# A graph layer with linear attention and experts on one core: heads in halves of the matrix array, another order of folds, masks, banks and results

## The chip, the cores and the metric

One core of a Trainium2 chip runs the kernel. The metric is device time in microseconds of one execution. TensorE (PE in the rows) multiplies, VectorE (DVE) and ScalarE (ACT) work on elements, GpSimd (POOL) makes constants, small copies and gathers, SyncE (SP) issues most transfers. A matrix product keeps one operand in the array (the "weights", loaded by a record of PEld) and streams the other through it (a record of PE); the result falls into one of eight banks of PSUM.

## The reference

1250 nodes of width 512 with 40,000 edges pass through a layer norm, a graph layer and a linear-attention mixer, whose results are added, and then through a layer norm and a feed-forward part with a shared and eight routed output projections. Cut to what matters here:

```python
xn = layernorm(x)
agg = segment_sum(xn[src], dst) / max(count, 1)
gnn = relu(layernorm(xn @ w_self.T + agg @ w_neigh.T + bias))
q, k, v = split(xn @ w_qkv)                     # 8 heads of 64
q_phi, k_phi = elu(q @ proj_mat) + 1, elu(k @ proj_mat) + 1
kv = einsum('nhf,nhd->hfd', k_phi, v)           # one 64x64 matrix for each head
z  = 1 / einsum('nhf,hf->nh', q_phi, k_phi.sum(0))
x  = x + gnn + einsum('nhf,hfd,nh->nhd', q_phi, kv, z) @ w_proj + b_proj
f  = layernorm(x)
h_shared, h_expert = swiglu(f @ shared_in_w.T), swiglu(f @ expert_in_w.T)
routed = cnt @ expert_out_bias
for e in range(8):                              # top 2 of the 4 experts of one group
    routed += comb[:, e] * (h_expert @ expert_out_weight[e].T)
out = x + h_shared @ shared_out_w.T + shared_out_b + routed
```

## The kernel before

The nodes are ten tiles of 125 rows. Every engine has its own list of instructions, written out by hand in the order in which it runs; engines wait for each other by semaphores. Nothing reorders the lists, so an instruction that waits holds back all that stands behind it on its engine.

**Numbers in two halves.** A product in full precision is three half-precision products: `split3` (L1272 in the rows) multiplies high by high, high by low and low by high parts. Weights come as 1 MB units of 32-bit numbers into staging buffers (SP), ACT's `unit` casts the high half (L411) and DVE's `unit` then takes the low half (L710), two instructions each for one unit of 128x2048 halves and two units at a time in the expert part.

**The start.** `WARM` multiplies constants 13 times (L1351). `fold` (L1295) multiplies a piece of the key weights by the block-diagonal projection `projbd`, which eight transfers of `proj_mat` fill; `wp_high` and `wp_low` take its result apart. `turn_x` (L1289) transposes a tile of normalised rows, `xT_high` and `xT_low` take it apart. `rows_high` (ACT L422) and `rows_low` (POOL L328) keep the same rows untransposed for the edges. `keys_mm` and `values_mm` use `split3`; `key_phi` (ACT) and `key_sum` (DVE) apply the feature map. After its own share of that, DVE works on the edge list (from L804 on): ranges, `extras_masks` (L883), one-hot matrices.

**Edges.** `count` (L1302) multiplies one-hot matrices into a block of an adjacency matrix, `spread` (L1309, L1314) multiplies such a block by the node rows, and ACT copies the block's sum out of bank 4 (L508) before the next block may write there. Two small products, L1409 and L1410, sum the masks of left-over edges; the number of left-over items is read into a register at the end (`items`), and a loop with that bound follows.

**Heads.** `kvacc` (L1327) adds up the state of a pair of heads: 128 key features by 128 value columns and a column of ones, in 32-bit numbers; of each 128x128 result only the two diagonal 64x64 quarters are of use. DVE copies these out of two banks into the zeroed block-diagonal `kvbd` (L986, L987). `att` (PE L1482) multiplies the query features of a pair of heads by `kvbd`, 128 deep, with two columns of sums at its end; DVE divides.

**Experts.** Routing sorts the tokens by expert into passes of 128 rows; which pass belongs to which expert is known only at run time. DVE writes nine borders as integers (`etab`, L1191), and each engine reads eight of them into registers (PE L1615, ACT L667, DVE L1233), ahead of eight loops of unknown length. In a pass PE transposes the next pass's gathered rows (`turn`, L1611) and multiplies this one's (24 matrix products, L1272). ACT copies the last product's result (`result`: L677, then the transfer to memory L679) and casts the high half of the next rows (`high`, L672); DVE casts their low half (L1242). After an expert's last pass, at what is called a border here, ACT and DVE cast the next two weight units (`late_units`):

```python
for e in range(EXP):                                  # ACT
    with act.Fori(0 if e == 0 else starts[e - 1], ends[e]) as i:
        result(i)
        high(i + 1)
    for u in late_units(e):
        unit(u)
result(total)
```

`late_units` are two for experts 0 to 5 and none after. DVE's loop holds the cast alone, with the same units behind it, and PE's loop waits at a pass's start for both casts of that pass's rows.

## Time and profile before

| | |
|---|---|
| runs shown | 784.39, 780.72, 781.32 us, median 781.32 us |
| the profiled execution | 779.41 us, its span 777.6 us |
| mean granted clock of TensorE | 0.98 of 2.4 GHz |
| PE, PEld busy | 734.0 us (94%), 456.4 us (59%) |
| DVE, ACT, POOL busy | 409.9 us (53%), 262.7 us (34%), 168.0 us (22%) |
| matrix products on PE | 4217 records |

The span reaches from the first to the last instruction that the profile counts; the execution is 1.8 us longer. Shares of busy time are means over the whole span. A timeline row gives the start, the duration, the instruction, how many records were put together, and in brackets the idle time ahead of it with what ended it ("<-issue": nothing that the profile shows). The granted clock stands as a share of 2.4 GHz, so that 0.5 is the lower of TensorE's two levels, 1.2 GHz.

### The profile page before, as it was taken

Reading aid. Unit: us, or ns where it says so; the run is one execution under the profiler, and the core shown is the slowest. Engines: PE = TensorE matmul, PEld = TensorE weight load, DVE = VectorE, ACT = ScalarE, POOL = GpSimd, SP = SyncE. Lnnn points to the kernel's source line nnn. Section 1 sums busy time; section 2 is a strip of 40 time slices with the busy share of each in tenths; the row PEclk is TensorE's granted clock in tenths of the full one; section 3 lists DMA queues with packets and bytes.
Section 4 is the critical chain, followed back from the end, with each engine's and each line's share of the span. In section 5 each row is a group of like instructions: output and inputs, shape, how many; then the busy total and the mean of one; then the engine's idle time right before and its main releaser. Section 6 shows DMA issues by size and latency. Waiting matters only on the chain.

```text
span 777.6 us, 11923 instructions
## 1 busy us (share of the span) xinstructions
PE 734.0 (94%) x4217; PEld 456.4 (59%) x4217; DVE 409.9 (53%) x809; ACT 262.7 (34%) x387; POOL 168.0 (22%) x167
## 2 busy tenths in 40 slices
PE   4998999998799999999999999999889999999998
PEld 4664777775457755656575654445745555555554
DVE  4877987795457766696435442222146434421154
ACT  2761222222255223236534213333345524422000
POOL 3320000000006000002222224444612222211462
PEclk9999999999999999999999999999969999999999
DMA  9200002000004114001234320111367866333674
GB/s 239 91 1 0 1 2 79 31 1 1 13 2 135 55 62 156 1 0 27 54 98 145 107 54 17 46 48 55 109 211 247 324 234 231 122 122 125 191 206 133
DMA packets 24368, 73.37 MB, mean 94 GB/s; under 512 B 7138, under 2 KB 7484, under 8 KB 20225
## 3 DMA queue, kind: packets, MB, share of 16 engines
q1 hardware_dynamic: 8607, 39.74, 15.3%
q0 software_dynamic: 10624, 24.99, 11.1%
q10 hardware_dynamic: 5090, 8.01, 2.8%
q8 instruction: 30, 0.49, 0.3%
q14 instruction: 17, 0.14, 0.1%
HBM read 57.38 MB, written 15.31 MB: 93 GB/s over the span
## 4 chain that ended last, share of the span: by engine, by line
PE 77%; DVE 9%; ACT 7%; DMA 3%; issue 2%; ACTq 1%; POOL 0%; DVEq 0%; POOLq 0%
PE banks L1272 58%; PE banks L1314 6%; PE banks L1302 6%; PE banks L1611 2%; DMA y_rows<-xT 1%; ACT W L411 1%; PE banks L1327 1%; DMA big<-in_proj_mat 1%; DVE st L733 1%; PE banks L1295 1%; DVE W L710 1%; PE banks L1482 1%; DVE xn L1092 1%; ACT big L579 1%; ACTq L457 1%
## 5 line engine op out<-in xcount | busy, mean ns | idle before, releaser
L1272 PE MATMUL banks<-W,xT 128*125 128x512 f16 (+1 forms) x1392 | 319.9, 384 | 8.0 <-ACT xT L677 1.9
L1272 PEld LDWEIGHTS banks<-W,xT 128*125 128x125 f16 (+1 forms) x1392 | 166.0, 122 | 139.0 <-issue 17.6
L1272 PE MATMUL banks<-xT,W 128*128 128x500 f16 (+1 forms) x720 | 131.3, 344 | 1.8 <-DVE xn L1224 1.4
L1272 PEld LDWEIGHTS banks<-xT,W 128*128 128x128 f16 x720 | 70.7, 98 | 60.4 <-issue 4.4
L710 DVE SCALAR_TENSOR_TENSOR W<-stg,W 128x2048 f16<-128x2048 f32 x30 | 68.8, 2313 | 42.7 <-ACT W L411 42.7
L1272 PE MATMUL banks<-W,big 128*125 128x512 f16 x360 | 81.5, 380 | 0.0
L1242 DVE CAST xT<-banks 128x1024 f32 x23 | 28.1, 1222 | 73.4 <-PE banks L1611 73.4
L1272 PEld LDWEIGHTS banks<-W,big 128*125 128x125 f16 x360 | 48.3, 136 | 29.2 <-issue 2.3
L353 POOL DMA_INDIRECT xn<-h_rows,tokidx x28 | 35.1, 1253 | 125.8 <-PE banks L1611 119.6
L342 POOL TENSOR_TENSOR big<-xn,big 125x512 f16<-125x512 f32 x20 | 23.5, 1173 | 173.1 <-ACT big L594 173.1
L411 ACT ACTIVATE W<-stg 128x2048 f16<-128x2048 f32 x30 | 56.4, 1904 | 0.0
L336 POOL TENSOR_TENSOR x<-x,bproj 125x512 f32<-125x512 f32 x10 | 14.4, 1474 | 193.1 <-DVE big L975 193.1
L1314 PE MATMUL banks<-W,big 125*125 125x512 f16 x200 | 54.1, 393 | 0.6 <-ACT big L533 0.6
L1224 DVE SCALAR_TENSOR_TENSOR xn<-banks,xn 128x500 f32<-128x500 f32 (+1 forms) x24 | 14.2, 590 | 69.8 <-ACT xn L656 67.8
L677 ACT ACTIVATE xT<-banks 128x512 f32<-128x512 f32 x24 | 14.3, 597 | 70.4 <-PE banks L1272 50.7
L366 POOL TENSOR_TENSOR big<-xn,big 128x500 f16<-128x500 f32 (+1 forms) x24 | 22.6, 941 | 47.7 <-ACT big L659 47.5
L864 DVE TENSOR_TENSOR W<-big 125x2000 f16<-125x2000 f16 x26 | 31.1, 1198 | 3.3 <-DVE big L859 3.1
L1611 PE MATMUL banks<-ident,xn 128*128 128x128 f16 x384 | 27.3, 226 | 4.6 <-issue 3.2
L1611 PEld LDWEIGHTS banks<-ident,xn 128*128 (+1 forms) x384 | 24.8, 100 | 11.0 <-issue 5.4
L501 ACT ACTIVATE big<-banks 128x500 f16<-128x500 f32 (+1 forms) x27 | 14.2, 527 | 48.3 <-PE banks L1302 48.3
L656 ACT ACTIVATE xn<-banks 128x500 f32<-128x500 f32 (+1 forms) x24 | 12.4, 516 | 52.8 <-PE banks L1272 46.3
L1092 DVE SCALAR_TENSOR_TENSOR xn<-banks,xn 125x512 f32<-125x512 f32 x20 | 13.8, 690 | 31.0 <-ACT xn L590 30.9
(292 smaller groups left out, 861.3 us busy)
## 6 DMA issues: line engine op xcount, KB each, us to landing
stg<-in_units SPq DMA_DIRECT2D x30, 1024.0 KB, 5.0
y_rows<-xT ACTq DMA_DIRECT2D x29, 256.0 KB
h_rows<-big POOLq DMA_DIRECT2D x10, 500.0 KB, 3.6
out_x<-x SPq DMA_DIRECT2D x10, 224.0 KB
stg<-in_wqkT SPq DMA_DIRECT2D x2, 1024.0 KB, 11.5
x<-in_x SPq DMA_DIRECT2D x2, 896.0 KB
x<-in_x SPq DMA_DIRECT2D x1, 448.0 KB
xn<-h_rows,tokidx POOLq DMA_INDIRECT x28, 5.2
```

The costliest lines, as they stand in the source:

```text
L342: g.tensor_tensor(hrow[t % 2][:, HID + 512 * u:HID + 512 * (u + 1)], mscr[0:P, 1024 + 512 * u:1536 + 512 * u], hrow[t % 2][:, 512 * u:512 ...
L353: g.indirect_dma_start(hg[i % 2], None, h_rows, bass.IndirectOffsetOnAxis(ap=tokidx[:, i:i + 1], axis=0)).then_inc(g_in[i % 2], 16)
L366: g.tensor_tensor(hT[:, 1, j, c0:c0 + w], mscr[:, 1024 + 512 * (n % 2):1024 + 512 * (n % 2) + w], hT[:, 0, j, c0:c0 + w], ALU.subtract).th ...
L411: s.activation(W[:, u % NSLOT, 0, :], stg[:, u % NSTG, :], ACT.Copy, scale=WS).then_inc(S["w_h"], 1)
L710: v.scalar_tensor_tensor(out=W[:, u % NSLOT, 1, :], in0=stg[:, u % NSTG, :], scalar=WS, in1=W[:, u % NSLOT, 0, :], op0=ALU.mult, op1=ALU.s ...
L864: v.tensor_tensor(oht[z % RING], iotaK.unsqueeze(1).to_broadcast(wide), krel[k].rearrange("p (a b) -> p a b", b=2).unsqueeze(2).to_broadca ...
L1092: v.scalar_tensor_tensor(out=mscr[0:P, 1024 + 512 * u:1536 + 512 * u], in0=ps[2 * u + 1][0:P, :], scalar=HS / WS, in1=mscr[0:P, 512 * u:51 ...
L1242: v.tensor_copy(hgT[:, bass.ds((i + 1) % 2, 1), 1].rearrange("p z j n -> p (z j) n"), turned[1]).then_inc(S["hg_l"], 1)
L1272: ins = te.matmul(dst, lhs(sl, c), rhs(sr, c), start=(first and c == 0 and k == 0), stop=(last and c == n - 1 and k == 2))
L1302: ins = te.matmul(ps[q][:, h * KEYS:(h + 1) * KEYS], ohp[z][:, a, :, b], oht[z][:, a, :, b], start=(a == 0 and b == 0), stop=(a == CH // 2 ...
L1314: ins = te.matmul(ps[4][0:BLK, :], CT[z][0:P, t, :], xs[:, s, t, :], start=(t == 0 and s == 0), stop=(t == TILES - 1 and s == 1))
L1611: ins = te.matmul(turned[s][:, j, :], rows(s * HID + j * 128), ident16[:, :], start=True, stop=True)
```

## The change

At the **start** the transposes of tiles 0 and 1 stand ahead of the folds, and the four folds stand together; `proj_mat` comes in two transfers, not eight. ACT and DVE take apart the transposes ahead of the folds' results, as they now come, ACT's `rows_high` moves behind the keys' work, with `rows_high` 5 to 9 last, DVE's statistics of tiles 4 to 7 move into one block, and POOL begins `rows_low` only when all rows are normalised (`xn_rdy` 10). POOL no longer zeroes `kvbd`.

Among the **edges**, `kvacc(3)` moves behind the first count, the masks' two products move from step 1 to step 2, blocks alternate between banks 4 and 5 (a block's first product waits for the copy of the block before last), and `items` is read ahead of the last `spread`.

The **heads** go through halves of the array: `kvacc` is eight products of 64 columns of weights by 65, two heads side by side in the array's columns; `att` is eight products 64 deep by 65, two heads one above the other in its rows, into two banks. `kvbd` has 65 columns for each pair and is one copy.

The **borders** travel as two integers of four borders each (base `PACK`), two reads for each engine, and are divided out in registers. ACT's pass now casts ahead (`high(i + 1)`) and then waits for this pass's own product (`result(i + 1)`); the first result stands ahead of the two units before the loops.

```diff
-            for h in range(HEADS):
-                r, o = h // 2, HD * (h % 2)
-                act.dma_start(projbd[o:o + HD, r, o:o + HD], a["proj_mat"][h]).then_inc(S["ld_bd"], 16)
+            pm = a["proj_mat"].rearrange("(r h) d f -> h d r f", h=2)
+            for h in range(2):
+                o = HD * h
+                act.dma_start(projbd[o:o + HD, :, o:o + HD], pm[h]).then_inc(S["ld_bd"], 16)
...
+            pool.wait_ge(S["xn_rdy"], TILES)
             for t in range(TILES):
                 rows_low(t)
...
                 for r in range(PAIRS):
-
-                    ins = te.matmul(kvb[r // 2][:, (r % 2) * 129:(r % 2) * 129 + 129], kph[t % KPH][:, r * 128:(r + 1) * 128],
-                                    scr_v(t)[:, r, :], start=(t == 0 and r % 2 == 0), stop=(t == TILES - 1), skip_group_check=True)
+                    for h in range(2):
+                        q = slice(HD * h, HD * h + HD)
+                        n = 2 * r + h
+                        ins = te.matmul(kvb[0][q, r * (HD + 1):(r + 1) * (HD + 1)], kph[t % KPH][:, n * HD:(n + 1) * HD], scr_v(t)[:, n, :],
+                                        start=(t == 0 and r == 0), stop=(t == TILES - 1), skip_group_check=True, tile_position=(0, HD * h))
...
-                        if i >= 2:
-                            pe.wait_ge(S["agg_ev"], i - 1)
+                        if i >= 3:
+                            pe.wait_ge(S["agg_ev"], i - 2)
...
+                if g == 0:
+                    kvacc(3)
...
                 for r in range(PAIRS):
-                    ins = te.matmul(ps[2 * (t % 2) + r // 2][0:P, (r % 2) * 130:(r % 2) * 130 + 130],
-                                    qphi[:, r, t * P:(t + 1) * P], kvbd[:, r, :], start=True, stop=True)
+                    for h in range(2):
+                        q = slice(HD * h, HD * h + HD)
+                        ins = te.matmul(ps[2 * (t % 2) + h][0:P, r * (HD + 1):(r + 1) * (HD + 1)], qphi[q, r, t * P:(t + 1) * P], kvbd[q, r, :],
+                                        start=True, stop=True, tile_position=(HD * h, 0))
...
+        def borders(eng):
+            ends = []
+            for z in range(2):
+                four = eng.value_load(etab[0:1, z:z + 1], min_val=0, max_val=PACK ** 4 - 1)
+                for k in range(4):
+                    e = 4 * z + k
+                    ends.append(eng.snap((four // PACK ** k) % PACK, min_val=e + 1, max_val=NT - EXP + e + 1))
+            return ends
...
+            result(0)
             unit(U_EXP + 4)
             unit(U_EXP + 5)
             for e in range(EXP):
                 with act.Fori(0 if e == 0 else starts[e - 1], ends[e]) as i:
-                    result(i)
                     high(i + 1)
+                    result(i + 1)
                 for u in late_units(e):
                     unit(u)
-            result(total)
```

On ACT, from the cast of the first gathered rows (`xT<-banks 128x1024`) to the first border's units (`W<-stg`), the list before has the first two units ahead of the loop, and in the loop the result (`xT<-banks 128x512` and its transfer to `y_rows`) ahead of the cast:

```order
L682 ACTIVATE xT<-banks 128x1024 [waits turned]
L411 ACTIVATE W<-stg 128x2048 [waits h_mm,stg_in0]
L411 ACTIVATE W<-stg 128x2048 [waits h_mm,stg_in1]
...
L676 ISA [waits me_mm]
L677 ACTIVATE xT<-banks 128x512 [waits y_st]
L679 ISA [waits y_cp]
L679 DMA y_rows<-xT 128x512
...
L672 ISA [waits turned]
L672 ACTIVATE xT<-banks 128x1024
```

and with the change it reads

```order
L703 ACTIVATE xT<-banks 128x1024 [waits turned]
L698 ACTIVATE xT<-banks 128x512 [waits y_st,me_mm]
L700 DMA y_rows<-xT 128x512 [waits y_cp]
L423 ACTIVATE W<-stg 128x2048 [waits h_mm,stg_in0]
L423 ACTIVATE W<-stg 128x2048 [waits h_mm,stg_in1]
...
L693 ISA [waits turned]
L693 ACTIVATE xT<-banks 128x1024
L697 ISA [waits me_mm]
L698 ACTIVATE xT<-banks 128x512 [waits y_st]
L700 ISA [waits y_cp]
L700 DMA y_rows<-xT 128x512
```

The wait for the product (`me_mm`) now stands last in the loop, right ahead of the units that follow the loop.

On PE around the masks, the list before has `kvacc(3)` (`banks<-xn`) ahead of the counts and the masks' products (`1x390`) behind the second count:

```order
L1272 MATMUL banks<-W,xT 125x512 x11
L1327 MATMUL banks<-xn 128x129 [waits v_ev,k_rdy]
L1327 MATMUL banks<-xn 128x129 x3
L1302 MATMUL banks<-W 128x250 [waits oh_rdy,xT_rdy]
L1302 MATMUL banks<-W 128x250 x7
L1406 MATMUL banks<-big,tri 10x1 [waits ex_col]
L1302 MATMUL banks<-W 128x250 [waits oh_rdy]
L1302 MATMUL banks<-W 128x250 x7
L1409 MATMUL banks<-big,ones 1x390 [waits ex_sum]
L1410 MATMUL banks<-big,ones 1x390
L1272 MATMUL banks<-W,xT 125x512 [waits v_ev]
```

and with the change

```order
L1320 MATMUL banks<-W 128x250 x7
L1425 MATMUL banks<-big,tri 10x1 [waits ex_col]
L1347 MATMUL banks<-xn 64x65 [waits v_ev,k_rdy]
L1347 MATMUL banks<-xn 64x65 x7
L1320 MATMUL banks<-W 128x250 [waits oh_rdy]
L1320 MATMUL banks<-W 128x250 x7
L1290 MATMUL banks<-W,xT 125x512 [waits v_ev]
L1290 MATMUL banks<-W,xT 125x512 x11
L1320 MATMUL banks<-gcat 128x250 [waits oh_rdy]
L1320 MATMUL banks<-gcat 128x250 x7
L1428 MATMUL banks<-big,ones 1x390 [waits ex_sum]
L1429 MATMUL banks<-big,ones 1x390
```

A set of values products (L1290, L1272 before) and a count now stand between the second count and the masks' products, and the heads' products have 64x65 results.

## Rows read from the trace of the kernel before

**Rows 1.** The page: chain that ended last, shares by engine

```profile
PE 77%; DVE 9%; ACT 7%; DMA 3%; issue 2%; ACTq 1%; POOL 0%; DVEq 0%; POOLq 0%
```

**Rows 2.** Windows, expert passes: start:end, PE, PEld, DVE, ACT, POOL, clock, DMA

```profile
571.00:712.00 141.00, 139.86 (x881) 72.03 (x882) 55.32 (x35) 57.23 (x56) 28.18 (x22) 0.98 0.61 213
```

**Rows 3.** Timeline, PE, 0 to 46: start, us, instruction, [idle <-releaser]

```profile
14.78 2.47 PE L1295 MATMUL banks<-big,stg 128*128 128x128 f32 x16 [3.88 <-DMA big<-in_proj_mat]
...
20.04 0.59 PE L1289 MATMUL banks<-ident,xn 125*128 125x125 f32 x4
...
23.49 5.36 PE L1272 MATMUL banks<-W,xT 128*125 128x512 f16 x24 [1.53 <-DVE W L754]
```

**Rows 4.** Timeline of PE, 40 to 110 us

```profile
43.62 5.39 PE L1272 MATMUL banks<-W,xT 128*125 128x512 f16 x24 [1.38 <-DVE W L710]
...
72.18 0.81 PE L1409 MATMUL banks<-big,ones 10*1 10x390 f32 x2 [2.77 <-DVE big L883]
...
73.58 4.49 PE L1272 MATMUL banks<-W,xT 128*125 128x512 f16 x12
...
86.47 2.75 PE L1272 MATMUL banks<-W,xT 128*125 128x512 f16 x12
```

**Rows 5.** Timeline of DVE, 40 to 110 us

```profile
45.92 0.65 DVE L809 TENSOR_REDUCE big<-big 80x4 f32<-80x500 int32 x1
...
73.75 0.68 DVE L867 TENSOR_TENSOR gcat<-big 125x1024 f16<-125x1024 f16 x1
```

**Rows 6.** Timeline of ACT and POOL, 0 to 46 us

```profile
22.53 2.19 ACT L422 ACTIVATE W<-xn 125x512 f16<-125x512 f32 x4
...
39.00 2.28 POOL L328 TENSOR_TENSOR W<-xn,W 125x512 f16<-125x512 f32 x2 [1.21 <-ACT W L422]
```

**Rows 7.** Timeline of PE, 172 to 206 us

```profile
182.32 0.19 PE L1309 MATMUL banks<-ones,big 125*125 125x1 f16 x1 [0.78 <-ACT big L508]
...
189.24 1.08 PE L1302 MATMUL banks<-W 125*128 125x250 f16 x8 [1.84 <-issue]
```

**Rows 8.** Groups by line: busy us, mean ns, idle; a timeline row

```profile
L1482 PE MATMUL banks<-kvbd,big 128*125 128x130 f32 x80 | 10.7, 275 | 0.1
...
L1482 PEld LDWEIGHTS banks<-kvbd,big 128*125 128x125 f32 x80 | 10.2, 188 | 1.1 <-ACT xn L553 0.3
...
66.24 1.13 PE L1327 MATMUL banks<-xn 125*128 125x129 f32 x8 [0.78 <-ACT xn L451]
```

**Rows 9.** Timeline of ACT, first and last border of experts

```profile
581.21 3.70 ACT L411 ACTIVATE W<-stg 128x2048 f16<-128x2048 f32 x2
...
585.20 0.60 ACT L677 ACTIVATE xT<-banks 128x512 f32<-128x512 f32 x1 [0.29 <-PE banks L1272]
...
585.98 0.34 ACTq L679 DMA_DIRECT2D y_rows<-xT  x1
...
669.63 3.70 ACT L411 ACTIVATE W<-stg 128x2048 f16<-128x2048 f32 x2
```

**Rows 10.** Timeline of DVE and of PE around the first border

```profile
583.15 4.49 DVE L710 SCALAR_TENSOR_TENSOR W<-stg,W 128x2048 f16<-128x2048 f32 x2 [1.99 <-ACT W L411]
...
587.56 1.22 DVE L1242 CAST xT<-banks 128x1024 f32 x1
...
584.91 1.06 PE L1611 MATMUL banks<-ident,xn 128*128 128x128 f16 x16
...
591.18 1.06 PE L1611 MATMUL banks<-ident,xn 128*128 128x128 f16 x16
```

**Rows 11.** Timeline of PE and of ACT, start of the expert passes

```profile
563.54 1.87 PE L1611 MATMUL banks<-ident,xn 128*128 128x128 f16 x16 [3.23 <-issue]
...
571.01 7.79 PE L1272 MATMUL banks<-W,xT 128*128 128x512 f16 x24 [1.43 <-ACT xT L677]
...
566.63 3.70 ACT L411 ACTIVATE W<-stg 128x2048 f16<-128x2048 f32 x2
```

**Rows 12.** Window of PE's values product after the masks; columns as in rows 2

```profile
74.40:77.70 3.30, 3.30 (x10) 1.77 (x9) 3.30 (x10) 0.00 (x0) 0.00 (x0) 0.51 0.00 0
```

More of the change, by code:

```diff
@@ L143, in build @@
         projbd = big[:, 7 * 1024:8 * 1024].bitcast(F32).rearrange("p (r n) -> p r n", r=PAIRS)
-        kvbd = sb("kvbd", [128, PAIRS, 130])
+        kvbd = sb("kvbd", [128, PAIRS, HD + 1])
         gcat = sb("gcat", [P, 4 * DIM])
@@ L460, in _ @@
             sqrts(*GROUPS[0])
+            xT_high(0)
+            xT_high(1)
             wp_high(0, ps[2])
             wp_high(1, ps[7])
-            xT_high(0)
-            xT_high(1)
             wp_high(2, ps[3])
+            wp_high(3, ps[6])
             xT_high(2)
-            wp_high(3, ps[6])
             xT_high(3)
-            for t in range(4):
-                rows_high(t)
+            rows_high(0)
+            key_relu(0)
+            rows_high(1)
+            rows_high(2)
+            key_relu(1)
             sqrts(*LATER)
-            key_phi(0)
-            key_phi(1)
+            key_exp(0)
+            key_exp(1)
             xT_high(4)
@@ L487, in _ @@
             key_phi(4)
-            rows_high(8)
-            rows_high(9)
+            for t in range(5, TILES):
+                rows_high(t)
             key_phi(5)
@@ L507, in aggregate_out @@
                     act.wait_ge(S["k_rdy"], TILES)
-                s.activation(aggacc[0:BLK, i, :], ps[4][0:BLK, :], ACT.Copy).then_inc(S["agg_ev"], 1)
+                s.activation(aggacc[0:BLK, i, :], ps[4 + i % 2][0:BLK, :], ACT.Copy).then_inc(S["agg_ev"], 1)
             for g in range(NFIX):
@@ L663, in _ @@
                         unit(U_EXP + n // 4 - 1)
-            act.wait_ge(S["etab_rdy"], 1)
-            starts = [act.value_load(etab[0:1, e:e + 1], min_val=e, max_val=NT - EXP + e) for e in range(1, EXP + 1)]
-            ends, total = starts, starts[EXP - 1]
+                    if n == 21:
+                        act.wait_ge(S["etab_rdy"], 1)
+                        starts = borders(act)
+                        ends, total = starts, starts[EXP - 1]
             def high(i):
@@ L782, in _ @@
             xT_low(3)
+            dve.wait_ge(S["ld_x1"], 16 * len(PARTS))
+            for t in range(4, 8):
+                v.bn_stats(st[:, t, :], x[:, t, :])
             dve.wait_ge(S["ld_x2"], 16 * len(PARTS))
@@ L981, in _ @@
                         dve.wait_ge(S["kvacc_mm"], TILES)
-                        for z in range(2):
-                            kv2 = kvb[z][:, 0:258].rearrange("p (r n) -> p r n", r=2)
-                            for h in range(2):
-                                q = slice(HD * h, HD * h + HD)
-                                v.tensor_copy(kvbd[q, 2 * z:2 * z + 2, HD * h:HD * h + HD], kv2[q, :, HD * h:HD * h + HD]).then_inc(S["kvbd_rdy"], 1)
-                                v.tensor_copy(kvbd[q, 2 * z:2 * z + 2, 128 + h:129 + h], kv2[q, :, 128:129]).then_inc(S["kvbd_rdy"], 1)
+                        v.tensor_copy(kvbd[:, :, :], kvb[0][:, 0:PAIRS * (HD + 1)].rearrange("p (r n) -> p r n", r=PAIRS)).then_inc(S["kvbd_rdy"], 1)
@@ L989, in att @@
             def att(t):
-                for z in range(2):
-                    pa = ps[2 * (t % 2) + z][0:P, 0:260].rearrange("p (r n) -> p r n", r=2)
-                    zz = rs[:, 6 + t % 2, 4 * z:4 * z + 4].rearrange("p (r h) -> p r h", r=2)
-                    if z == 0:
+                for h in range(2):
+                    pa = ps[2 * (t % 2) + h][0:P, 0:PAIRS * (HD + 1)].rearrange("p (r n) -> p r n", r=PAIRS)
+                    if h == 0:
                         dve.wait_ge(S["at_mm"], t + 1)
-                    v.reciprocal(zz, pa[:, :, 128:130]).then_inc(S["at_z"], 1)
@@ L1229, in _ @@
                         unit(U_EXP + n // 4 - 1)
-            dve.wait_ge(S["etab_rdy"], 1)
-            starts = [dve.value_load(etab[0:1, e:e + 1], min_val=e, max_val=NT - EXP + e) for e in range(1, EXP + 1)]
-            ends, total = starts, starts[EXP - 1]
+                    if n == 21:
+                        dve.wait_ge(S["etab_rdy"], 1)
+                        starts = borders(dve)
+                        ends, total = starts, starts[EXP - 1]
             dve.wait_ge(S["turned"], 1)
@@ L1313, in spread @@
                     for s in range(2):
-                        ins = te.matmul(ps[4][0:BLK, :], CT[z][0:P, t, :], xs[:, s, t, :], start=(t == 0 and s == 0), stop=(t == TILES - 1 and s == 1))
+                        ins = te.matmul(ps[4 + z][0:BLK, :], CT[z][0:P, t, :], xs[:, s, t, :], start=(t == 0 and s == 0), stop=(t == TILES - 1 and s == 1))
                 return ins
@@ L1393, in _ @@
             values_mm(3)
-            kvacc(3)
             pe.wait_ge(S["xT_rdy"], TILES)
@@ L1614, in _ @@
             pe.wait_ge(S["etab_rdy"], 1)
-            starts = [pe.value_load(etab[0:1, e:e + 1], min_val=e, max_val=NT - EXP + e) for e in range(1, EXP + 1)]
+            starts = borders(pe)
             ends, total = starts, starts[EXP - 1]
```

97 lines of the change are left out of this document (51 added, 46 removed).

## The prediction

> **What bounds the kernel now.** I read the page first: PE is busy for 94% of the span, and 77% of the chain that ended last is PE [rows 1]. So a part pays only where PE idles or multiplies less, and costs where PE waits. Next the windows: over the expert passes, from 571 to 712 us, PE is busy for 139.86 of 141 us at a granted clock of 0.98 [rows 2]. Nothing is to be gained inside that stretch; whatever holds PE there is loss. Then the timelines of PE for its idle times, each with its releaser, and what the clock does behind them. The reader is to see idle times in the first 25 us [rows 3], at the mask sums [rows 4], near the edges' end [rows 7], and just ahead of the passes [rows 11]; then the border of two experts, where ACT and DVE cast weights inside PE's full stretch [rows 9, 10].
>
> **The clock.** PE's longest idle times were 3.88 us ahead of the folds, 2.77 at the masks and 3.23 ahead of the passes [rows 3, 4, 11], and the work behind two of these has a comparison: the values product behind the masks took 4.49 us, where the same 12 products take 2.75 [rows 4], and the first turn of the passes took 1.87, where later ones take 1.06 [rows 10, 11]. In the window behind the masks the granted clock was 0.51, so the lower level, 1.2 GHz, for 3.30 us [rows 12]: half of that, 1.65 us, is lost. Behind idle times of 1.53 and 1.38 us the keys products took 5.36 and 5.39 us, so nothing was lost [rows 3, 4].
>
> **The change part by part.** The sum is made against the profiled execution, 779.4 us, which is 1.9 below the median of the runs shown.
>
> *Start.* From 14.78 to 23.49 PE has two folds in 2.47 us, two more at much the same, four transposes at 0.59 and the idle 1.53 [rows 3]. Two transposes go into the wait for `proj_mat`: -1.2. Six issues fewer at about 0.34 us, the time of another transfer of ACT [rows 9], could land it 2.0 sooner; it shares the queues with the node rows, so I take -1.2. The idle 1.53 goes, since the casts of a fold's result now run beside other folds. That is -3.9, say -4; the ends are 0 and -5.4, both idle times whole. Late next is the edge work on DVE, which began at 45.92 [rows 5] and now waits for the row copies, moved behind the keys' work: five on ACT at 0.55 and then POOL's at 1.14, of which two ended at 41.28 before [rows 6]. It has room for about the same 4 us, not for more. POOL's wait for all rows delays its copies and nothing else; the constant it no longer writes had no reader that waited. DVE's statistics, moved past the casts, delay the later rows' scaling, which the wait of the row copies already contains.
>
> *Masks.* The 2.77 idle, the 1.74 of slow clock behind it (4.49 less 2.75) and the 0.78 in front of `kvacc(3)` [rows 4, 8] are 5.3. DVE can start the masks 1.9 earlier, by `kvacc(3)` and its wait (1.13 and 0.78) that no longer stand ahead of the first count [rows 8]. But the third count comes at once after the values product, and its one-hot matrix was ready only at 74.43 [rows 5], now about 72.5; PE would be there by about 71, so some 1.6 us of idle time stays, below the length that slowed the clock. So -3.7; the ends are -5.3 and 0.
>
> *Banks.* The wait of 0.78 for the copy out of bank 4 and the 1.84 around the register read go [rows 7]: -2.6, with 0 as the other end if the read still ends last.
>
> *Heads.* No row of this kernel has products in parts of the array. `att` has 80 records in 10.7 us of PE, and its weight loads are as dense, 10.2 us [rows 8]; `kvacc` took 1.13 us for one tile's eight records [rows 8], so some 21 us for both. Twice the records, each about half as wide: if two halves run side by side, half of it goes, -10.5. If they run one after the other, `kvacc` has half the weight columns and half the streamed ones in twice the records, 0; `att` has weights of the same 125 columns, and its loads double, +10.2. I take 0, the middle, since the loads, not the streams, fill these stretches and nothing in the trace shows them overlapping. The seven copies fewer to `kvbd` lie beside PE work: 0. The Trainium skill, TensorEngine Tiling (Array Packing), says under Key Properties that different tiles load and multiply in parallel, under Theoretical Speedup that a dimension of 64 gives up to 2x, and, against this change, that a change of the tiling mode drains TensorE and that column tiling disables the fast weight load. By the first the sum would be 10.5 lower, which is the rival below; a drain has no price there, and no run here shows one yet.
>
> *Reads and the first result.* PE's first turn stood behind 3.23 us of idle time labelled issue, the eight register reads [rows 11]. With two it waits for the gathered rows instead, which I put at 0.4 sooner; ends 0 and -1. `result(0)` ahead of the two units: ACT did the units from 566.63 to 570.33 and then the result that PE waited for, 1.43 idle and starting its first pass at 571.01 [rows 11]. About 2.3 of it goes, and 0.8 of the 7.79 us that the pass took (5.36 at full clock [rows 3]). Sum -3.5; ends 0 and -6.
>
> *Borders.* Here ACT's new order tells. Before, at the first border, ACT cast ahead, then began the two units at 581.21, with the pass still running; DVE's halves followed from 583.15 and ended at 587.64, its cast of the next rows at 588.78, and PE wanted it at 591.18 [rows 9, 10]. With the change ACT waits for the last pass's end before the units: the result was copied at 585.20 and its transfer's issue ended at 586.32 [rows 9]. The units start there, about 586.4, so 5.2 later. DVE's list is the same, so its cast for the next pass stands behind the units' low halves, which now end at 592.8; the cast takes until 594.0, and PE is held for **2.9 us**, until about 594.1. ACT's own cast, behind the units, ends at 591.1, just in time. Behind the stall the passes run at their period of 6.27 [rows 10], so nothing is won back: PE has no slack. Units of this kind stand at six borders, the first at 581.21, the last at 669.63 [rows 9]: **+17.4**. And 2.9 us is as long as the idle times that the slow clock followed, so I add 1.65 each: **+9.9**. The ends of the two together are 0, if DVE's cast is not late, and +33 (a stall larger by one, six times).
>
> The sum: -4 - 3.7 - 2.6 + 0 - 3.5 + 17.4 + 9.9 = +13.5, so **793 us**.
>
> **The rivals.**
>
> *The stall without the slow clock.* The same, less 9.9: 783. For it: each stall stands alone between passes that keep PE full [rows 2], and shorter idle times cost nothing. Against: ahead of the masks PE was at work too, and 2.77 us were enough [rows 4].
>
> *Halves that cost.* Should loads run one after the other, `att` adds some 9 us: 802. For it: loads as long as the streams [rows 8].
>
> *Halves side by side.* Some 9 us less: 784. For it: each record streams 65 columns, not 130, and uses half of the array, so that two need not share it; against it, no row shows two at once. The Trainium skill's Key Properties, above, would have it so.
>
> *No stall: the end on the other side.* If DVE's cast ends before PE's next turn, six us after the last pass's end, the borders cost nothing, and the other parts alone give 779.4 - 13.8, so 766. It decides at one point: DVE's two low halves over by 590 where I have 592.8, as if ACT's casts of 1.85 us each began ahead of the result after all, because the loop that I read as waiting for its own pass's product waits for the one before. Against it: the waits in the listed order, and the durations above, which leave 2.9 us to be found.
>
> **How the numbers follow.** A measurement of this kernel tells about 0.5% from no change, so 777.4 to 785.2 around the median is "same". My forecast, stall and slow clock, has 0.45 (its own range 786 to 800, from the ends of start, masks and heads that partly cancel). Costly halves 0.10: slower too, 0.55 together. Stall without slow clock 0.15 and halves side by side 0.10: the same, 0.25. No stall 0.20: faster. The range takes in all but the last and the tail of the costly one: 776 to 804.
>
> **What would show it.** Right: in the changed profile PE idle about 2.9 us ahead of the second turn after a border, ended by DVE's cast, six times, with a granted clock near 0.5 behind it; ACT's units starting behind the result; the keys at about 19.5; no 2.77 at the masks. The heads' part is right if PE's busy time on its two lines stays near 21 us. Wrong: no idle time at the borders, or one ended by a weight unit; PE's passes shorter than 6.27; a mask stage with a new idle time of over 2 us.

## The result, and the profile after

The changed kernel took 800.98 us (median of 4 runs, 798.40 to 803.74) beside 782.86 before; the ratio of the two is 1.0233, with a 95% interval of 1.0184 to 1.0282. That is 18 us slower. The profiled execution of the changed kernel took 803.74 us with a span of 801.8, the slowest of the four, at a mean granted clock of 0.968 of 2.4 GHz; the fastest, 798.40, had 0.978. Its page, engines' busy time and chain, to be held against [rows 1]:

```profile
PE 748.5 (93%) x4377; PEld 456.2 (57%) x4377; DVE 411.0 (51%) x803; ACT 262.8 (33%) x387; POOL 163.7 (20%) x166
...
PE 74%; DVE 12%; ACT 8%; issue 4%; DMA 1%; ACTq 0%; DVEq 0%; POOL 0%; SPq 0%
```

PE is busy 14.5 us longer for the same work (the 160 records more are the halved heads), and DVE, ACT and "issue" have gained shares of the chain. Where that is shows on PE's timeline at the border behind the first expert, which answers to [rows 10]:

```profile
576.37 5.35 PE L1290 MATMUL banks<-W,xT 128*128 128x512 f16 x24
...
584.94 2.21 PE L1633 MATMUL banks<-ident,xn 128*128 128x128 f16 x16 [3.22 <-DVE xT L1260]
...
587.04 6.49 PE L1290 MATMUL banks<-W,xT 128*128 128x512 f16 x24
...
603.10 2.27 PE L1633 MATMUL banks<-ident,xn 128*128 128x128 f16 x16 [3.30 <-DVE xT L1260]
```

The first expert's last pass ends at 575.5, the next expert's first pass runs at once, and at the turn behind it PE is idle for 3.22 us, ended by DVE's cast of the rows. The same comes at 603.10, and six times in all; the other four are 3.24 to 3.29 us, 19.6 us together. Behind each idle time the turn takes 2.20 to 2.27 us where it took 1.06, 7.0 us too long in all, and the pass 5.93 to 7.36 where it took 5.35, 7.1 us in all. That is **33.6 us**, the whole loss and more.

ACT and then DVE at the same border, which answers to [rows 9, 10]:

```profile
575.58 0.60 ACT L698 ACTIVATE xT<-banks 128x512 f32<-128x512 f32 x1 [3.84 <-PE banks L1290]
...
576.97 3.71 ACT L423 ACTIVATE W<-stg 128x2048 f16<-128x2048 f32 x2 [0.80 <-ACT xT L698]
...
578.91 4.49 DVE L731 SCALAR_TENSOR_TENSOR W<-stg,W 128x2048 f16<-128x2048 f32 x2 [7.37 <-ACT W L423]
...
583.33 1.22 DVE L1260 CAST xT<-banks 128x1024 f32 x1
```

ACT's two units (L423) now stand behind the copy of the last pass's result (L698); before, they began during that pass. They start at 576.97, 1.4 us behind the start of that copy, DVE's low halves end at 583.40 and its cast of the next rows at 584.55. PE wanted those rows at 581.7.

The clock behind the first stall, as windows (columns as in [rows 2]):

```profile
584.90:587.00 2.10, 2.06 (x16) 1.59 (x16) 0.00 (x0) 0.00 (x0) 0.00 (x0) 0.76 1.00 370
...
587.00:588.20 1.20, 1.20 (x5) 0.43 (x4) 0.84 (x1) 0.87 (x1) 0.78 (x1) 0.50 1.03 432
```

The granted clock falls to 0.50, the lower level, some 1 us into the turn, and stays there for some 2 us of the pass. (Why the turn is slow from its start, while the clock is still at 1.00, the experiments show.)

At the other places, on PE's timeline (answering to [rows 3, 4]):

```profile
18.42 7.96 PE L1290 MATMUL banks<-W,xT 128*125 128x512 f16 x36 [0.65 <-DVE W L775]
...
42.17 4.31 PE L1290 MATMUL banks<-W,xT 128*125 128x512 f16 x12 [2.01 <-ACT big L457]
...
69.45 1.08 PE L1320 MATMUL banks<-gcat 125*128 125x250 f16 x8 [1.87 <-DVE gcat L886]
...
75.79 3.54 PE L1290 MATMUL banks<-W,xT 128*125 128x512 f16 x12
```

The keys start at 18.42 where they started at 23.49, 5.1 sooner. Then PE waits 2.01 us at 42.17 for ACT's activations of the keys (L457), which stand behind five row copies; 4.31 us for twelve products is slow clock too (0.63 from 42.2 to 46.4). At the masks the idle 2.77 has become 1.87, ahead of the third count, and the products behind it are slow as before (3.54 us where 2.75 is the full clock). DVE's edge work began here, answering to [rows 5]:

```profile
42.17 0.65 DVE L828 TENSOR_REDUCE big<-big 80x4 f32<-80x500 int32 x1 [2.19 <-issue]
```

That is 3.75 us sooner. The heads, as groups by line, first `att` (L1504) and then `kvacc` (L1347), products and weight loads (busy us, mean ns | idle), which answers to [rows 8]:

```profile
L1504 PE MATMUL banks<-kvbd,big 64*125 64x65 f32 x160 | 10.9, 275 | 0.0
...
L1504 PEld LDWEIGHTS banks<-kvbd,big 64*125 64x125 f32 x160 | 9.5, 185 | 3.2 <-issue 2.9 <-DVE xn L1015 0.2
...
L1347 PE MATMUL banks<-xn 125*64 125x65 f32 x128 | 5.9, 240 | 0.0
...
L1347 PEld LDWEIGHTS banks<-xn 125*64 125x64 f32 x128 | 4.8, 148 | 3.6 <-issue 3.6
```

and `kvacc` in the kernel before:

```profile
L1327 PE MATMUL banks<-xn 125*128 125x129 f32 x64 | 8.6, 276 | 0.8 <-ACT xn L451 0.8
...
L1327 PEld LDWEIGHTS banks<-xn 125*128 125x128 f32 x64 | 8.2, 191 | 2.0 <-issue 1.2
```

By busy time `att` is as long in halves as whole, 10.9 for 10.7 us; `kvacc` is shorter, 5.9 for 8.6 in these groups, and 7.4 for 10.7 with the rest of its records. But records overlap, and what PE pays is the step from one tile to the next. Two of `att`'s steps, products and weight loads with the change:

```profile
247.03 1.09 PE L1504 MATMUL banks<-kvbd,big 64*125 64x65 f32 x16
...
251.22 1.09 PE L1504 MATMUL banks<-kvbd,big 64*125 64x65 f32 x16
...
247.03 0.95 PEld L1504 LDWEIGHTS banks<-kvbd,big 64*125 64x125 f32 x16 [0.39 <-issue]
```

and before:

```profile
249.57 1.05 PE L1482 MATMUL banks<-kvbd,big 128*125 128x130 f32 x8
...
253.48 1.05 PE L1482 MATMUL banks<-kvbd,big 128*125 128x130 f32 x8
...
249.36 1.07 PEld L1482 LDWEIGHTS banks<-kvbd,big 128*125 128x125 f32 x8
```

The step, with the same other work in it and the clock at 1.00 in both, is 4.19 us in halves and 3.91 whole. Whole, the first weight load runs 0.21 us ahead of the first product; in halves the two begin together. From the first `att` to the last transpose behind it PE takes 36.8 us, not 35.2: 1.6 longer. `kvacc`'s step, from the last spread ahead of it to the count behind it, is 1.17 us (from 115.52) for 1.35 (from 120.11 before), so some 1.8 us are won over ten tiles (an estimate from this one step), and not the 3.3 of the records. Together the halves win and lose about the same.

The passes start here, answering to [rows 11]:

```profile
556.82 1.05 PE L1633 MATMUL banks<-ident,xn 128*128 128x128 f16 x16 [1.91 <-POOLq L370]
...
561.67 7.22 PE L1290 MATMUL banks<-W,xT 128*128 128x512 f16 x24
```

The first turn stands behind 1.91 us instead of 3.23, now for the gathered rows, and the first pass follows the second turn without the 1.43 us.

In sums, of the one profile each: PE's first turn starts 6.7 us sooner (556.82 for 563.54), and from there to the last part's first product the passes take 184.6 us, not 153.7. That is 30.9 more: 33.6 lost at the borders, 2.7 won at the first result.

### The profile page after: what moved, and what is told of

Its sections match the earlier page's. It is cut to its first block, busy times and chain, and to the rows that moved or that the text cites. A ratio compares the mean times of both kernels' runs of the same rounds, so it can differ in the third digit from the quotient of the medians.

```text
span 801.8 us, 12149 instructions
## 1 busy us (share of the span) xinstructions
PE 748.5 (93%) x4377; PEld 456.2 (57%) x4377; DVE 411.0 (51%) x803; ACT 262.8 (33%) x387; POOL 163.7 (20%) x166
## 4 chain that ended last, share of the span: by engine, by line
PE 74%; DVE 12%; ACT 8%; issue 4%; DMA 1%; ACTq 0%; DVEq 0%; POOL 0%; SPq 0%
PE banks L1290 53%; PE banks L1332 6%; PE banks L1320 6%; PE banks L1633 3%; ACT W L423 2%; DVE W L731 2%; DVE st L754 1%; PE banks L1504 1%; DVE xT L1260 1%; PE banks L1313 1%; DVE xn L1104 1%; PE banks L1347 1%; DMA x<-in_x 1%; PE banks L1513 1%; ACT xn L576 1%
## 5 line engine op out<-in xcount | busy, mean ns | idle before, releaser
L1290 PE MATMUL banks<-W,xT 128*125 128x512 f16 (+1 forms) x1392 | 327.1, 390 | 6.2 <-ACT big L457 2.0
L1290 PEld LDWEIGHTS banks<-W,xT 128*125 128x125 f16 (+1 forms) x1392 | 167.8, 123 | 141.0 <-issue 23.9
L1290 PE MATMUL banks<-xT,W 128*128 128x500 f16 (+1 forms) x720 | 132.1, 346 | 1.8 <-DVE xn L1242 1.4
L1290 PEld LDWEIGHTS banks<-xT,W 128*128 128x128 f16 x720 | 70.9, 99 | 61.1 <-issue 5.4
L1290 PE MATMUL banks<-W,big 128*125 128x512 f16 x360 | 81.5, 380 | 0.0
L1290 PEld LDWEIGHTS banks<-W,big 128*125 128x125 f16 x360 | 48.3, 136 | 29.2 <-issue 2.3
L365 POOL DMA_INDIRECT xn<-h_rows,tokidx x28 | 28.6, 1020 | 161.4 <-PE banks L1633 155.6
L423 ACT ACTIVATE W<-stg 128x2048 f16<-128x2048 f32 x30 | 56.5, 1904 | 5.5 <-ACT xT L698 5.5
L1633 PE MATMUL banks<-ident,xn 128*128 128x128 f16 x384 | 33.8, 234 | 22.9 <-DVE xT L1260 19.6
L1633 PEld LDWEIGHTS banks<-ident,xn 128*128 (+1 forms) x384 | 28.1, 99 | 33.2 <-issue 26.3
L698 ACT ACTIVATE xT<-banks 128x512 f32<-128x512 f32 x24 | 14.3, 597 | 74.3 <-PE banks L1290 74.3
L693 ACT ACTIVATE xT<-banks 128x1024 f32 x23 | 23.4, 1018 | 40.6 <-PE banks L1633 36.1
```

What stands on the lines that cost most here:

```text
L365: g.indirect_dma_start(hg[i % 2], None, h_rows, bass.IndirectOffsetOnAxis(ap=tokidx[:, i:i + 1], axis=0)).then_inc(g_in[i % 2], 16)
L423: s.activation(W[:, u % NSLOT, 0, :], stg[:, u % NSTG, :], ACT.Copy, scale=WS).then_inc(S["w_h"], 1)
L693: s.activation(hgT[:, bass.ds(i % 2, 1), 0].rearrange("p z j n -> p (z j) n"), turned[0], ACT.Copy).then_inc(S["hg_h"], 1)
L1290: ins = te.matmul(dst, lhs(sl, c), rhs(sr, c), start=(first and c == 0 and k == 0), stop=(last and c == n - 1 and k == 2))
L1633: ins = te.matmul(turned[s][:, j, :], rows(s * HID + j * 128), ident16[:, :], start=True, stop=True)
```

## The experiments

**The pass order undone, and alone.** `old_pass` is the changed kernel with

```diff
-            result(0)
             unit(U_EXP + 4)
             unit(U_EXP + 5)
...
-                    high(i + 1)
-                    result(i + 1)
+                    result(i)
+                    high(i + 1)
...
+            result(total)
```

> The changed kernel with ACT's expert passes as before the change (result ahead of the cast in each pass, the first result behind the two units); all other parts as changed. If the loss lies at the borders (six stalls of 3.2 to 3.3 us in the changed trace, 19.6 together, and 14.0 of slow clock behind them), 33.6 us go and some 2.3 come back for the first result: about 770 us, faster than before the change. If the loss lies in the start, the masks or the halved heads, it stays above 790.

Measured: 769.96 us, ratio to before 0.9837 (0.9791 to 0.9884). The first border's turn and pass on PE:

```profile
583.64 1.06 PE L1633 MATMUL banks<-ident,xn 128*128 128x128 f16 x16
...
584.77 5.35 PE L1290 MATMUL banks<-W,xT 128*128 128x512 f16 x24
```

No idle time, 1.06 and 5.35 us. The kernel before, with nothing but ACT's new order (the same lines the other way), is `pass_alone`:

> The kernel before with only ACT's new pass order (first result ahead of the units, cast ahead of the result). Border theory: six stalls with slow clock, 33.6 less about 2.5 for the first result, so about 814 us. If the other parts of the change make the loss, or are needed for it, it stays within 5 us of 783.

Measured: 813.17 us, ratio 1.0389 (1.0335 to 1.0444). PE's first border:

```profile
587.61 5.35 PE L1272 MATMUL banks<-W,xT 128*128 128x512 f16 x24
...
596.15 2.20 PE L1611 MATMUL banks<-ident,xn 128*128 128x128 f16 x16 [3.19 <-DVE xT L1242]
```

The same stall, 3.19 us, and the same slow turn. The two runs show that ACT's order makes the whole loss, 31 us either way, and that all the rest of the change is a gain of 12 us.

**Is it the idle time that slows what follows?** `border_fill` gives PE work at the border:

```diff
+                if late_units(e):
+                    for k in range(48):
+                        te.matmul(ps[7][:, 0:128], ident16[:, :], ident16[:, :], start=True, stop=True)
```

> The changed kernel with 48 small products of constants on PE into an unused bank (about 3.1 us, nothing reads them) behind each of the first six experts' passes, where PE stood idle. If the slow clock comes from the idle time, the turn behind a border takes 1.06 us again and the pass 5.35: about 14 us less, 787 us. If it comes from something else at the border, the turns stay at 2.2 and the time stays at 801. If the small products delay PE or ACT themselves, it is above 801.

Measured: 794.52 us, ratio 1.0167 (1.0119 to 1.0215), between the two. PE's timeline, two turns and a pass behind the first border:

```profile
571.34 1.80 PE L1634 MATMUL banks<-ident,xn 128*128 128x128 f16 x16
...
578.31 2.20 PE L1634 MATMUL banks<-ident,xn 128*128 128x128 f16 x16
...
580.46 5.35 PE L1291 MATMUL banks<-W,xT 128*128 128x512 f16 x24
```

The window of the second of these turns (columns as in [rows 2]):

```profile
578.30:580.50 2.20, 2.20 (x18) 1.57 (x18) 0.00 (x0) 0.60 (x1) 0.00 (x0) 1.00 1.06 398
```

The small products stand one pass ahead of the place where PE was idle. They hold PE for 2.7 us, and by the time of the next turn DVE's cast is just done (at 577.92, 0.4 us ahead of the turn). So PE is hardly idle, the passes take 5.35 us again, and the clock is back (mean 0.987 to 0.996 in the four runs). The theory of the clock holds for the passes. But the turns still take 1.80 and 2.20 us, at a granted clock of 1.00. I had put the whole of that to the clock, and it is something else.

`fill_static` is `border_fill` with another operand for the turns in the passes:

```diff
-                    turn(lambda o: hg2[:, bass.ds(nx + o, 128)])
+                    turn(lambda o: hT[:, o // HID, (o % HID) // 128, 0:128])
```

> The run with small products at the borders, with PE's turns in the passes reading fixed columns instead of the gathered rows, whose place comes from a register (so the routed experts' part of the output is left out). In that run the turns behind a border and behind the wait took 1.8 to 2.2 us at full granted clock, at any transfer load. If they are bound by the making of addresses when PE's queue is not ahead, they take 1.06 now: about 10 us less, 784. If the wait itself, or reading beside transfers, slows them, 794.

Measured: 790.16 us, ratio 1.0103 (1.0061 to 1.0145):

```profile
574.68 1.06 PE L1634 MATMUL banks<-ident,big 128*128 128x128 f16 x16
...
582.92 1.06 PE L1634 MATMUL banks<-ident,big 128*128 128x128 f16 x16 [2.00 <-DVE xT L1261]
...
583.82 5.34 PE L1291 MATMUL banks<-W,xT 128*128 128x512 f16 x24
```

The turns take 1.06 us at once, behind small products and behind 2.00 us of idle time. The fixed columns lie in another tile, so the tile could be the cause; but the first turn of all, ahead of the loops, reads the gathered rows themselves at fixed places. In `border_fill`, that turn and the first one in the loops that ran wholly at a clock of 1.00:

```profile
550.24 1.05 PE L1634 MATMUL banks<-ident,xn 128*128 128x128 f16 x16 [1.53 <-POOLq L371]
...
561.30 2.22 PE L1634 MATMUL banks<-ident,xn 128*128 128x128 f16 x16
```

So it was the addresses. In `border_fill` PE's queue runs one register instruction for each of the 368 products of the turns with a place from a register, and `fill_static` has none on this line (durations in ns: shortest, median, longest):

```profile
L1634 PEldq FUSED_REGOPS  x368: 46/46/123, 552.8 to 721.2; - x184
```

Where a turn's columns come from a register, its 16 products come every 130 ns or so (2.2 us) if PE's list has just had to wait for DVE's cast, every 110 to 120 ns (1.80 to 1.95 us) right behind the small products, and every 66 ns (1.06 us) in most turns behind a full pass that had no such wait. The quick turns have the register instructions too; presumably the list runs them ahead while PE is at the pass. Transfers play no part: in the kernel before, turns of 1.06 us ran at 410 to 442 GB/s, and the turn of 1.80 us at 571.34 ran beside 1 GB/s. The time fell by 4 us and not 10, since PE now comes sooner to a cast that is as late as ever, and waits 0.64 to 2.00 us there.

**The units back, the early result kept.** `peeled` takes each expert's last pass out of ACT's loop:

```diff
-                with act.Fori(0 if e == 0 else starts[e - 1], ends[e]) as i:
+                last = act.snap(ends[e] - 1, min_val=e, max_val=NT - EXP + e)
+                with act.Fori(0 if e == 0 else starts[e - 1], last) as i:
                     high(i + 1)
                     result(i + 1)
+                high(last + 1)
                 for u in late_units(e):
                     unit(u)
+                result(last + 1)
```

> The changed kernel with each expert's last pass taken out of ACT's loop, so that the two units stand between the cast and the last result, as in the order before; the first result stays ahead of the first units. Border theory: no stall at the borders, 33.6 us less, about 767 us, some 2 us below the run with the old pass. If a late result itself holds PE (the product's bank), PE waits some 3 us at each border for ACT's copy and the time stays above 785.

Measured: 769.92 us, ratio 0.9850 (0.9791 to 0.9909), the same as `old_pass`. The stalls are gone. Two waits of PE for a result's copy remain, 1.63 and 2.08 us; the first of them, with ACT's copy of the first border's result and the copy that PE waited for:

```profile
584.28 0.60 ACT L698 ACTIVATE xT<-banks 128x512 f32<-128x512 f32 x1
...
592.16 0.60 ACT L698 ACTIVATE xT<-banks 128x512 f32<-128x512 f32 x1 [5.40 <-DMA y_rows<-xT]
...
592.94 5.35 PE L1293 MATMUL banks<-W,xT 128*128 128x512 f16 x24 [1.63 <-ACT xT L698]
```

The border's own result, behind the units, is copied 0.1 us behind its product's end and holds nothing. The late copy is the next one, and it waited for the transfer of the result before it to memory. The old order has this wait too, in some profiles: 1.52 us at 592.85 in `masks_late`, 1.83 in `rows_split`, and none so long in `old_pass`. So it doesn't come from the early first result. Whether that result won its 2 us here, four runs between 766.77 and 773.72 us don't show.

**The parts that gained.** `whole_heads` is `old_pass` with `kvacc`, `att`, `kvbd`, the spreads' one bank and the place where `items` is read as in the kernel before (whole heads need bank 5, so they go together):

```diff
-                    for h in range(2):
-                        q = slice(HD * h, HD * h + HD)
...
+                    ins = te.matmul(kvb[r // 2][:, (r % 2) * 129:(r % 2) * 129 + 129], kph[t % KPH][:, r * 128:(r + 1) * 128],
...
-                        if i >= 3:
-                            pe.wait_ge(S["agg_ev"], i - 2)
+                        if i >= 2:
+                            pe.wait_ge(S["agg_ev"], i - 1)
```

> The kernel with the old pass, and with whole heads and one bank for the spreads again (the heads whole need bank 5, so the two go together). From the changed trace: kvacc was 10.7 us busy and is 7.4 in halves, att 10.7 and 10.9, the two waits at the bank 0.78 and 1.84. So about 6 us more than the old pass: 776. If the halves gained nothing, 772.5; if they cost, 770 or less; if they had gained the full half of both, 783.

Measured: 770.83 us, ratio 0.9876 (0.9844 to 0.9907), not told apart from `old_pass` (0.9837): 3 us by the ratios, with intervals that overlap. On PE's timeline both waits are back:

```profile
178.97 0.19 PE L1335 MATMUL banks<-ones,big 125*125 125x1 f16 x1 [0.78 <-ACT big L530]
...
185.90 1.08 PE L1328 MATMUL banks<-W 125*128 125x250 f16 x8 [1.85 <-issue]
```

and the transposes of the means start at 198.61, where `old_pass` has 193.77: 4.8 us, 2.6 of them the two waits and some 1.8 `kvacc`. Then `att` gives 1.6 back: its stage is as short as before the change, 35.2 us. That leaves some 3 us, and not the 6 that I had from busy times. The clock can hide as much: in these two profiles PE is 1.6 us sooner at the last of `att`'s transposes in `whole_heads` (266.58 for 268.15), since `old_pass` ran parts of the stretch at the lower level. How, two windows show, behind the same idle time of 3.16 us among the transposes of the means (columns as in [rows 2]). The changed kernel:

```profile
198.60:203.70 5.10, 5.10 (x15) 1.94 (x14) 0.68 (x1) 0.59 (x1) 0.00 (x0) 0.50 0.00 0
```

`whole_heads`, behind 3.15 us:

```profile
203.00:208.00 5.00, 3.79 (x24) 2.23 (x22) 0.90 (x2) 2.62 (x6) 0.00 (x0) 1.00 0.00 0
```

One ran at 0.50, one at 1.00, with the same work and the same wait. Executions of one kernel differ by 5 us and more, the slower ones with the lower mean clock (`old_masks`: 768.82 us at 0.991, 778.32 at 0.980).

`old_masks` is `old_pass` with `kvacc(3)` and the masks' products in their old places:

```diff
             values_mm(3)
+            kvacc(3)
...
-                if g == 2:
+                if g == 1:
                     pe.wait_ge(S["ex_sum"], 1)
...
-                if g == 0:
-                    kvacc(3)
```

> The kernel with the old pass, with kvacc(3) and the masks' products where they were. If moving them was worth what the prediction said (3.7 us), 773.7. If it only moved the wait to the third count (idle of 1.87 us in the changed trace, and slow clock behind it as before), within 1 us of 770.

Measured: 771.13 us, ratio 0.9890 (0.9849 to 0.9931), no difference that can be told. PE's wait is back at its old length:

```profile
68.68 0.81 PE L1429 MATMUL banks<-big,ones 10*1 10x390 f32 x2 [2.77 <-DVE big L902]
```

The first spread starts at 81.75 here, and between 78.84 and 81.53 in five profiles with the masks moved: 0 to 3 us, by whether the clock fell behind the 1.87 (0.52 in the changed kernel, 1.00 in `peeled`).

`rows_split` is `old_pass` with three of ACT's row copies moved:

```diff
-            for t in range(5, TILES):
-                rows_high(t)
+            rows_high(5)
+            rows_high(6)
             key_phi(5)
+            for t in range(7, TILES):
+                rows_high(t)
```

> The kernel with the old pass, with ACT's row copies 7 to 9 behind the next keys' activations, 5 and 6 ahead of them. The changed trace has PE idle 2.01 us for those activations and 1.6 of slow clock behind. If that is a loss of its own, 3 to 3.5 us less: 766.5. If the edge work on DVE sets the end of this stage anyway, PE waits as much longer at the third count, and the time stays within 1 of 770.

Measured: 771.03 us, ratio 0.9873 (0.9847 to 0.9898): no gain that can be told. The idle time at the keys is gone, and a new one stands 6 us later, for DVE's ranges of the edge list:

```profile
48.71 0.26 PE L1401 MATMUL banks<-ident,big 80*50 80x80 f32 x1 [2.12 <-DVE big L851]
```

So DVE's edge work sets this stage, much as the second theory had it, though PE's wait stands earlier than it said.

**Towards a better version.** `masks_late` is `rows_split` with the masks made at step 6, multiplied at step 8 into banks 5 and 6, read at step 9, and PE's wait for the table that comes of them moved from step 4 to step 12 (the cut shows the steps of DVE and of the products):

```diff
-                if g == 1:
+                if g == 6:
                     extras_masks()
...
-                if g == 3:
+                if g == 9:
                     extras_table()
...
-                if g == 2:
+                if g == 8:
                     pe.wait_ge(S["ex_sum"], 1)
```

> The kernel with the old pass and split row copies, with the masks and their products moved six steps further among the edges, into banks 5 and 6, where PE and not DVE sets the pace. If the third count waits only because DVE makes the masks ahead of its one-hot matrix, the idle 1.85 us and the slow clock behind it go: 2 to 5 us less, 766 to 769. If DVE's one-hot matrices are late by themselves, the wait stays and the time with it, 771.

Measured: 769.11 us, ratio 0.9836 (0.9805 to 0.9867). The idle 1.85 us ahead of the third count is gone; one of 1.00 comes later:

```profile
90.16 1.07 PE L1326 MATMUL banks<-gcat 125*128 125x250 f16 x8 [1.00 <-DVE gcat L888]
```

`best` is `masks_late` with the first result ahead of the units, and the old order in the passes:

```diff
+            result(0)
             unit(U_EXP + 4)
             unit(U_EXP + 5)
+            high(1)
             for e in range(EXP):
-                with act.Fori(0 if e == 0 else starts[e - 1], ends[e]) as i:
+                with act.Fori(1 if e == 0 else starts[e - 1], ends[e]) as i:
                     result(i)
                     high(i + 1)
```

> The same, and ACT copies the first result ahead of the two units before the passes, with the old order in the passes. PE's 1.4 us ahead of the first pass go, and some of the slow clock behind it: 1.5 to 2.5 us less than without, 764 to 767. If the units then hold the next cast instead, as the runs with the peeled pass hint (1.6 us at a border), no change.

Measured: 766.92 us, ratio 0.9809 (0.9779 to 0.9839): 2.2 us less than `masks_late`, within their intervals, and PE's 1.4 us ahead of the first pass are gone. `best_means` changes one table besides:

```diff
-MEANS = [(0, 1, 2), (3, 4, 5), (6, 7), (8, 9)] + [()] * 8
+MEANS = [(0, 1), (2, 3), (4, 5), (6, 7), (8, 9)] + [()] * 7
```

> The same, with the transposes of the means spread two by two over five query products instead of three, three, two, two. The idle 3.16 and 2.09 us of PE there, which stand in every trace, go but for some 0.5 us, and with them the slow clock that followed in most executions (0 to 5 us): 5 to 9 us less, about 758. If DVE's scaling of the means is late by itself, 2 us less at most.

Measured: **764.38 us, ratio 0.9774 (0.9744 to 0.9804)**, faster than before and than the change. PE's idle 3.16 and 2.09 us shrink to one of 0.62, and the products right behind are at full clock:

```profile
195.12 1.20 PE L1485 MATMUL banks<-ident,big 125*128 125x125 f32 x8 [0.62 <-DVE big L991]
...
198.69 1.08 PE L1485 MATMUL banks<-ident,big 125*128 125x125 f32 x8
```

It is 2.5 us less than `best`, again within the intervals, and less than I expected: two waits of 0.77 and 0.60 us for ACT's query activations come up behind, and the clock fell behind those (0.54 from 225 to 232).

## Why the prediction was right, and where its terms were off

The forecast was 793 us. The time, 801, lies in the stated range of 776 to 804 and 1 us above the forecast's own, 786 to 800; the likeliest case, stall and slow clock, is the one that came. Of the 8 us between, 3.5 are the base (one execution of 779.4 for a median of 782.86). The rest is about the 6.3 more that the borders lost, less 1.5 more won outside the passes.

**Borders.** The mechanism, the place, the six times and the releaser were as forecast, and both runs of the pass order show it. The stall was 3.22 to 3.30 us, where I had 2.9: ACT's units began 0.2 us later than I put them (1.39 us behind the start of the result's copy, for 1.2), and PE's turn began 0.39 us behind the end of DVE's cast, for which I had 0.1. The term for the clock was mis-sized, and half of its reason was wrong. I took "so I add 1.65 each" from the masks and a first turn of 1.87 us. The pass lost about 1.2 us each by the clock, 7.1 in all where I had 9.9. The turn lost another 1.15 each, 7.0 in all, by register addresses behind a wait, for which I had no term; `border_fill` and `fill_static` part the two. The first turn, which I read beside it, has fixed addresses, ran at 0.50 and so showed the clock alone.

**Outside the passes.** `old_pass` is 12.2 us faster than before, where start, masks, banks, heads and reads had -10.7. That the two are so near is partly luck: the terms for the masks and for the heads came out otherwise than written, as below, and no run undoes the start alone.

**Start.** -4 was about right at its end (DVE's edge work 3.75 us sooner), and what comes late next was the row copies, as written. I had not seen that they would also hold the keys' activations, and so PE for 2.01 us; `rows_split` shows that this costs nothing, since PE would wait for DVE's ranges instead.

**Masks.** -3.7 failed. "Some 1.6 us of idle time stays, below the length that slowed the clock" was the step: 1.87 stayed, and the clock did fall behind it in some executions. Measured, 0 to 3 us, and no difference in the time. A length of idle time below which the clock holds cannot be read from a few gaps of one execution: 3.16 us were followed by either level. Among PE's longest idle times I had also left out two that stand in the kernel before, at the transposes of the means, the longer of them

```profile
206.13 0.62 PE L1456 MATMUL banks<-ident,big 125*128 125x125 f32 x4 [3.16 <-DVE big L964]
```

which only `best_means` then took up.

**Banks.** -2.6: both waits are gone in the changed trace and back in `whole_heads`.

**Heads.** I took 0 between -10.5 and +10.2, and some 0 came, but as the sum of two effects that I had not seen: by PE's steps the columns (`kvacc`) won 1.8 us and the rows (`att`) lost 1.6. The sign that I named, busy time near 21 us on the two lines, was 18.3 for 21.4, and can't tell this. I also wrote that nothing in the trace shows the loads overlapping; the row did, with 80 loads of 188 ns (15.0 us) in 10.2 us of busy time, and in halves 160 of 185 ns (29.6 us) stand in 9.5. In columns, each load has half the columns (148 ns for 191) and each stream 65; in rows, each load keeps its 125 columns (185 ns for 188) and there are twice as many in the same time. Whether two halves multiply at once, and why a step with rows in halves is longer, no run here shows. The Trainium skill (TensorEngine Tiling (Array Packing), Theoretical Speedup) has up to 2x for a dimension of 64. Here the whole products filled the array already, half of each for nothing, and the trace gives 1.45x in busy time by columns and 1.0x by rows, and less than that in the steps.

**Reads and the first result.** -3.5 in all, of which 3.1 for the result. Its 2.3 for the wait was too much from the start: the row has 1.43 us of idle time there. The passes' balance above gives 2.7, which takes in that the first turn ran at the full clock this time (1.05 us for 1.87), and `best` 2.2 beside `masks_late`, within their intervals. The first turn's wait fell by 1.3 us, where I had 0.4.

**Rivals.** No stall (766) fell: in effect it is `old_pass` at 770, which shows what the change would have given without its last part. The stall without slow clock fell with the windows. Costly halves (802) and halves side by side (784) fell with the steps: `att` cost 1.6 us and not 9, `kvacc` won 1.8 and not half of its 10.7. That 802 is the nearest number to the time is chance.

## What to carry to other kernels

In a loop whose end is unknown, work that stands behind the loop waits for the loop's last wait. Before moving a wait to the end of a pass, look at what stands behind the last pass on that engine and on the engines that follow it, and ask when they begin. A stall on the bounding engine can cost more than its length: price what follows it at the lower clock, and product by product where addresses come from registers. And when a change makes records smaller, compare the step from one tile to the next, not the sum of the records: here the sum said 3.1 us won where the steps say 0.2.

## What the runs showed of the hardware that I had not expected

Products whose operand's place comes from a register took 130 ns each behind a wait of PE and 110 to 120 ns behind small products, at a granted clock of 1.00, and 66 ns in most turns behind a full pass; with fixed places they took 66 ns in all three, at that clock. The granted clock behind one and the same idle time is not the same in every execution: behind 3.16 us it was 0.50 in one profile and 1.00 in another, and the mean clock of the four runs of the changed kernel went from 0.968 to 0.978 as their times went from 803.74 to 798.40 us. And two heads in halves of the array's rows took as long by their records as one 128-deep product of both, but made PE's step longer, 4.19 us for 3.91.
